# The passage from the last attention stage to the last linear layer: loads in steps, transposes of B inside the last product, batch 15 completed later

### What is the reference?

```python
# x, ctx: (16, 128, 1024) fp32, four stages
x = x + tanh(g_xattn[0]) * _L0_xattn_ref(_layernorm(x), ctx, ctx, ...)
x = x + tanh(g_ffn[0])   * _L0_ffn_ref(_layernorm(x), W, bias, A, Bf, coeffs, scales)
x = x + tanh(g_xattn[1]) * _L1_xattn_ref(_layernorm(x), ctx, ctx, ctx, ...)
x = x + tanh(g_ffn[1])   * _L1_ffn_ref(_layernorm(x), lora_A, lora_B, W, bias, lora_weights)

def _L1_xattn_ref(q, k, c, s, ...):
    qp = Wq @ instance_norm(q) + bq;  kp = Wk @ instance_norm(k) + bk;  sp = Ws @ s + bs_
    attn = softmax(qp.T @ kp)                      # 1024 x 1024 per batch
    mean, mean_sq = attn on sp, attn on sp * sp
    std = sqrt(relu(mean_sq - mean * mean))
    return instance_norm(c) * std + mean

def _L1_ffn_ref(x, lora_A, lora_B, W, bias, lora_weights):   # 8 adapters of rank 16
    return x @ W.T + bias + sum_n 2 * lora_weights[n] * (x @ lora_A[n].T) @ lora_B[n].T
```

### What does the change do?

W's rows are loaded two tiles at a time, each pair once its buffers come free, at heads 58, 59, 61 and 62, and no longer all eight at head 61. The factors come at head 58; B and A come at head 61, after the last head's transfers, and no longer at head 60, ahead of them. The transposes of B stand between the halves of the last head's product. In the last linear layer the slots of W rotate through four PSUM tiles, and the transposes run two slices ahead of the products. For batch 15, the root of the variance, the addition to X and the statistics move into the linear layer's block: its floored variance is kept in `std_last`, its context rows are loaded into `ctx_last`, and `complete_last` runs after VectorE's slices of W. The remaining parts of the diff split `load_lora` into `load_lora_factors`, `load_lora_b` and `load_lora_a`, pass the layer to `w_slot`, and name the gains of the context `ctx_gain`.

```diff
@@ -784,15 +805,17 @@
                           ALU.subtract).then_inc(L["S"]["b_tail"], 1)
 
 
-def w_slot(env, j):
+def w_slot(env, layer, j):
 
     work, turn, acc = env["work_ps"], env["turn_ps"], env["acc_ps"]
-    return (acc, work[1], turn, acc, work[0], work[1], turn, acc)[j]
+    if layer == 0:
+        return (acc, work[1], turn, acc, work[0], work[1], turn, acc)[j]
+    return (work[0], work[1], turn, acc)[j % 4]
 
...
@@ -935,6 +958,9 @@
                  "xn_done x_biased turned blocks_turned landed0 landed1 xt_head xt_tail mm x_new row_stats row_aggr row_kept pair_clear stored")
         S = {n: sem(n) for n in names.split()}
         landed = S["landed0"], S["landed1"]
+
+        known, head_at = (slice(0, NB), NT - 1) if layer == 0 else (slice(0, NB - 1), NT - 2)
+        std_last, ctx_last = env["last_rows"]
...
@@ -1003,20 +1029,30 @@
                 mm.then_inc(S["x_turned"], 1)
 
 
-            lora_products(pe, env, lora, 2)
-            for j in range(3, NT):
-                if j == 4:
-                    if layer == 0:
+            if layer == 0:
+                lora_products(pe, env, lora, 2)
+                for j in range(3, NT):
+                    if j == 4:
                         pe.wait_ge(S["x_tail"], 2)
                     else:
-                        pe.wait_ge(env["attention_sems"]["p_exp"], 8 * NB)
-                else:
-                    pe.wait_ge(S["w_tail"], {3: 1, 5: 2, 6: 3, 7: 4}[j])
-                turn_w(pe, env, lora, j, ident)
-                if j == NT - 1:
-                    pe.wait_ge(S["w_tail"], 5)
-                    turn(0, work_ps[0])
-                lora_products(pe, env, lora, j)
+                        pe.wait_ge(S["w_tail"], {3: 1, 5: 2, 6: 3, 7: 4}[j])
+                    turn_w(pe, env, lora, j, ident)
+                    if j == NT - 1:
+                        pe.wait_ge(S["w_tail"], 5)
+                        turn(0, work_ps[0])
+                    lora_products(pe, env, lora, j)
+            else:
+                pe.wait_ge(L["a_tail"], 1)
+                pe.wait_ge(L["b_tail"], 1)
+                for j in range(2, NT):
+                    if j >= 4:
+                        pe.wait_ge(S["w_tail"], j - 3)
+                    turn_w(pe, env, lora, j, ident)
+                    lora_products(pe, env, lora, j - 2)
+                pe.wait_ge(S["w_tail"], 5)
+                turn(0, work_ps[0])
+                for j in range(NT - 2, NT):
+                    lora_products(pe, env, lora, j)
 
             def body(b, par, first, last):
                 wait(pe, S["xt_tail"], b + 1)
@@ -1053,14 +1089,20 @@
                 wait(act, S["mm"], b - 1)
                 act.activation(grouped(xt[par][0]), by_tile(land[par]), ACT.Copy).then_inc(S["xt_head"], 1)
 
+            def roots(batches, done):
+                act.wait_ge(S["var_eps"], done)
+                act.activation(st[:, 2, batches], st[:, 1, batches], ACT.Sqrt).then_inc(S["root"], 1)
+
+            if layer == 1:
+                roots(known, 1)
+                act.activation(std_last, std_last, ACT.Sqrt).then_inc(AS["root"], 1)
             for j in range(NT):
-                if j == NT - 1:
+                if j == head_at:
                     head(0, 0, work_ps[0])
-                if j == 1:
-                    act.wait_ge(S["var_eps"], 1)
-                    act.activation(st[:, 2, :], st[:, 1, :], ACT.Sqrt).then_inc(S["root"], 1)
+                if j == 1 and layer == 0:
+                    roots(known, 1)
                 act.wait_ge(L["w_merged"], j + 1)
-                act.activation(wt[0][:, j, :], flat(w_slot(env, j)[:]), ACT.Copy).then_inc(S["w_head"], 1)
+                act.activation(wt[0][:, j, :], flat(w_slot(env, layer, j)[:]), ACT.Copy).then_inc(S["w_head"], 1)
@@ -1073,6 +1115,8 @@
                 act.activation(at, at, ACT.Square, bias=sums[:, 1:2], accum_out=sums[:, 2:3]).then_inc(AS["c_square"], 1)
 
             head(1, 1)
+            if layer == 1:
+                roots(slice(NB - 1, NB), 2)
             for b in range(2, NB):
                 landed_head(b, b % 2)
...
@@ -1094,6 +1138,8 @@
                     wait(dve, S["turned"], b)
                 else:
                     wait(dve, S["blocks_turned"], b - 2)
+                if isinstance(b, int) and b >= known.stop:
+                    dve.wait_ge(S["rstd_done"], 2)
...
@@ -1121,9 +1167,33 @@
                 dve.tensor_tensor(grouped(xt[par][1]), by_tile(land[par]), f32(grouped(xt[par][0])),
                                   ALU.subtract).then_inc(S["xt_tail"], 1)
 
+            def scales(batches, done):
+                dve.wait_ge(S["root"], done)
+                dve.reciprocal(st[:, 0, batches], st[:, 2, batches]).then_inc(S["rstd_done"], 1)
+
+            def variances(batches):
+                dve.tensor_scalar(st[:, 1, batches], mv[:, batches, 1], LN_EPS, None, ALU.add).then_inc(
+                    S["var_eps"], 1)
+
+            def complete_last():
+
+                b = NB - 1
+                dve.wait_ge(AS["root"], NB)
+                dve.wait_ge(AS["knf_loaded"], 16 * NB)
+                dve.scalar_tensor_tensor(ctx_last, ctx_last, env["c_sums"][:, b, 1:2], std_last, ALU.add,
+                                         ALU.mult).then_inc(AS["u_done"], 1)
+                dve.wait_ge(AS["u_done"], NB)
+                dve.scalar_tensor_tensor(X[:, b, :], ctx_last, env["ctx_gain"][:, b:b + 1], X[:, b, :], ALU.mult,
+                                         ALU.add).then_inc(AS["x_new"], 1)
+                updated_stats(dve, env, b, AS, mv)
+                dve.wait_ge(AS["row_kept"], NB)
+                variances(slice(b, NB))
...
+
             def body(b, par, first, left):
                 if first:
                     tail(1, 1)
+                    if layer == 1:
+                        scales(slice(NB - 1, NB), 2)
                 if left >= 2:
                     norm_x(b + 2)
                     turn_blocks(b + 2, par)
@@ -1142,19 +1212,20 @@
                 dve.tensor_tensor(x_wts[1][:], x_ps, f32(x_wts[0][:]), ALU.subtract).then_inc(S["x_tail"], 1)
                 dve.tensor_copy(env["x_raw"][:, 0:2], x_ps[:, 0:2]).then_inc(S["x_tail"], 1)
 
-            dve.tensor_scalar(st[:, 1, :], mv[:, :, 1], LN_EPS, None, ALU.add).then_inc(S["var_eps"], 1)
+            variances(known)
             for j in range(NT):
-                if j == NT - 1:
+                if j == head_at:
                     tail(0, 0, work_ps[0])
                     norm_x(1)
                 tail_w(j)
                 if j == 2:
-                    dve.wait_ge(S["root"], 1)
-                    dve.reciprocal(st[:, 0, :], st[:, 2, :]).then_inc(S["rstd_done"], 1)
+                    scales(known, 1)
                 if j == 3:
                     dve.wait_ge(S["rstd_done"], 1)
                     dve.wait_ge(S["bias_done"], 1)
                     norm_x(0)
+            if layer == 1:
+                complete_last()
             paired(dve, body, NB, outside=3)
 
 
...
@@ -1270,16 +1343,26 @@
                     load_ctx(b + 2)
                 if i == 0 and b >= 2:
                     load_ctx_again(b - 1)
-                if h == LAST - 3:
+                if h == LAST - 6:
+                    load_lora_factors(sp, env, 1)
+                if h == LAST - 5:
+                    sp.wait_ge(S["q_mm"], NB)
+                    load_w(sp, env, 1, (2, 3))
+                if h == LAST - 4:
+                    sp.wait_ge(S["sp_mm"], NB)
+                    sp.wait_ge(S["k_mm"], NB)
+                    load_w(sp, env, 1, (4, 5))
+                if h == LAST - 2:
                     sp.wait_ge(S["s_mm"], 2 * LAST + 2)
-                    load_lora(sp, env, 1, b_land[:])
-                if h == LAST - 2:
-                    sp.wait_ge(S["sp_mm"], NB)
-                    sp.wait_ge(S["q_mm"], NB)
-                    sp.wait_ge(S["k_mm"], NB)
+                    load_lora_b(sp, env, 1, b_land[:])
+                    sp.wait_ge(S["pv_mm"], LAST - 3)
+                    load_lora_a(sp, env, 1)
+                    load_w(sp, env, 1, (0, 1))
+                if h == LAST - 1:
                     sp.wait_ge(landed[0], 64 * 2 * NB)
-                    load_w(sp, env, 1)
-            load_ctx_again(NB - 1)
+                    load_w(sp, env, 1, (6, 7))
+            sp.wait_ge(lora["S"]["b_turned"], 1)
+            sp.dma_start(ctx_last, env["ctx_dram"][NB - 1]).then_inc(S["knf_loaded"], 16)
 
         @block.gpsimd
         def _(pool):
@@ -1410,21 +1493,15 @@
                 if i == 1 and 1 <= b + 1 < NB:
                     project_values(pe, env, turn_ps, ch, S["sp_mm"])
                 if h == LAST:
+                    weigh(h, range(NT // 2))
                     lora_turn_b(pe, lora, [turn_ps], ident)
-                if h >= 0:
+                    weigh(h, range(NT // 2, NT))
+                elif h >= 0:
                     weigh(h)
```

(48 more changed lines are left out.)

### What did one profiled run look like?

The page is one execution under the profiler, slowest core; times in us unless marked ns, Lnnn a source line. Parts: engine busy times, 40 slices in busy tenths (PEclk is TensorE's granted clock), DMA queues, the critical chain, the costliest instruction groups (busy, mean ns, idle before and its releaser), DMA issues. The chain is left out here.

```text
span 1687.6 us, 26835 instructions
## 1 busy us (share of the span) xinstructions
PE 1597.0 (95%) x10027; PEld 1423.4 (84%) x10027; DVE 1264.5 (75%) x1657; ACT 1024.5 (61%) x1620; POOL 794.0 (47%) x413
## 2 busy tenths in 40 slices
PE   5999999999999699999899999999999999689998
PEld 4889998999899687887699999999998999668887
DVE  3889998998998457776767887788777878466552
ACT  5787877788776424323677777777777776341110
POOL 2354445445444200000678888888887887600000
PEclk9999999999999899999999999999999999899999
DMA  8333233232323414331455677576666665704332
GB/s 307 84 81 87 63 88 100 64 82 78 93 64 89 124 37 125 99 99 50 107 125 138 141 144 147 146 141 141 138 155 135 147 148 128 212 13 112 94 93 75
DMA packets 146789, 189.71 MB, mean 112 GB/s; under 512 B 23408, under 2 KB 114672, under 8 KB 146672
## 3 DMA queue, kind: packets, MB, share of 16 engines
q1 hardware_dynamic: 146672, 188.17, 44.6%
HBM read 64.31 MB, written 8.45 MB: 43 GB/s over the span
## 5 line engine op out<-in xcount | busy, mean ns | idle before, releaser
L1305 POOL TENSOR_TENSOR x_pt_l<-x_pt_land,x_pt_h 128x1024 fp32r<-128x1024 f32 x128 | 305.0, 2404 | 122.5 <-ACT x_pt_h L1485 122.5
L1369 PE MATMUL acc<-x_pt_h,x_v_l 128*128 128x256 f32 x1024 | 291.4, 285 | 0.0
L1369 PE MATMUL acc<-x_pt_h,x_v_h 128*128 128x256 f32 x1024 | 290.7, 284 | 0.3 <-POOL x_pt_l L1305 0.3
L1369 PE MATMUL acc<-x_pt_l,x_v_h 128*128 128x256 f32 x1024 | 290.5, 284 | 0.0
L321 POOL TENSOR_TENSOR a_qs<-a_qs,a_qrec 128x1024 f32<-128x1024 f32 x64 | 121.9, 1905 | 285.8 <-DVE a_qrec L607 285.8
L1369 PEld LDWEIGHTS acc<-x_pt_h,x_v_h 128*128 128x128 f32 x1024 | 193.9, 189 | 3.2 <-POOL x_pt_l L1305 0.5
L1369 PEld LDWEIGHTS acc<-x_pt_l,x_v_h 128*128 128x128 f32 x1024 | 193.4, 189 | 2.6
L1369 PEld LDWEIGHTS acc<-x_pt_h,x_v_l 128*128 128x128 f32 x1024 | 193.7, 189 | 0.0
L1485 ACT ACTIVATE x_pt_h<-x_pt_land 128x1024 fp32r<-128x1024 f32 x128 | 128.3, 1050 | 82.0 <-PE acc L1369 59.6
L1564 DVE TENSOR_REDUCE x_smax<-work 128x1 f32<-128x1024 f32 x128 | 153.6, 1219 | 16.0 <-PE work L41 12.1
L1570 DVE STREAM_TRANSPOSE x_p<-x_p 128x1024 f32<-128x1024 f32 x128 | 156.5, 1237 | 9.8 <-ACT x_p L1478 2.6
(11 more groups left out here) (273 smaller groups left out, 4228.5 us busy)
## 6 DMA issues: line engine op xcount, KB each, us to landing
x_pt_land<-x_p SPq DMA_DIRECT2D x256, 256.0 KB, 4.9
a_qt<-a_qb SPq DMA_DIRECT2D x256, 128.0 KB, 2.7
f_lands<-f_blocks SPq DMA_DIRECT2D x112, 128.0 KB, 2.7
stage<-in_ctx SPq DMA_DIRECT2D x17, 512.0 KB, 4.1
X<-in_x SPq DMA_DIRECT2D x16, 512.0 KB, 12.7
w_rows<-in_L_ffn_W SPq DMA_DIRECT2D x16, 512.0 KB, 7.3
x_kn_f<-in_ctx SPq DMA_DIRECT2D x16, 512.0 KB, 6.1
x_rcp_all<-sums SPq DMA_DIRECT2D x64, 128.0 KB, 3.8
```

Source lines behind the costliest of these rows:

```text
L1305: pool.tensor_tensor(pt_l[h % 3][:, t], pt_land[h % 3][:, t], f32(pt_h[h % 2][:, t]), ALU.subtract).then_inc(S["pt_tail"], 1)
L1369: mm = pe.matmul(out, w[:, k, e, :], moving(x, k), start=k == 0 and e == 0 and n == 0, stop=k == NT - 1 and e == 1 and n == 2)
```

### What were the times without the change?

| | |
|---|---|
| median time | 1692.29 us |
| profiled execution | 1689.45 us, span 1687.6 us, mean clock of TensorE 0.988 |
| TensorE busy | 1597.0 us (95%) |
| VectorE, ScalarE, GpSimd busy | 1264.5 us (75%), 1024.5 us (61%), 794.0 us (47%) |
| 1440 to 1455 us: PE busy, share of the DMA engines | 14.17 us of 15, 0.65 to 1.08 |
| 1455 to 1465 us: PE busy, share of the DMA engines | 0.00 us of 10, 1.02 |
| 1465 to 1490 us: PE busy | 17.90 us of 25 |

### What did the forecast say?

The prediction took TensorE to bound the kernel wherever it has its operands, and to run dry in this passage. It summed 11.4 + 3.5 = 14.9 us, took off 0.5 us, and predicted 1678 us, range 1671 to 1685.

### What happened to the run time?

New time over old: 0.9952, so close to no change.

| | before | after |
|---|---|---|
| median of nine runs each | 1692.23 us | 1682.49 us |
| ratio of the times | | 0.9952, 95% interval 0.9937 to 0.9967 |
| profiled execution, span | 1689.45, 1687.6 us | 1688.65, 1686.7 us |
| TensorE busy | 1597.0 us | 1603.2 us |

The account below looks back on a forecast made before the run.

Parts of the forecast that it names:

- The sum: Whole passage from attention's end into the linear layer: 11.4 + 3.5 = 14.9 us won, less 0.5 us for W's early tiles.
- The last head's product starts 11.4 us earlier: TensorE, last attention head: blocks near 1452, subtraction done near 1458, so the product starts near 1458 and not 1469.3.
- 3.5 us won between that product and the linear layer: TensorE behind the last head's product: part of 6.9 us of waits and half-clock work saved, after floor and B's transposes.
- a wait of about 2.5 us at the end of the stage: End of the attention stage: it still ends behind the last variance and a floor, about 2.5 us after TensorE.
- Batch 15: Completing it (1.28 us twice, statistics, some 5 us of VectorE) fits under the linear layer's first product.
- Early tiles of W delaying the blocks by some 3 us, most of it hidden: Loads for heads 61 and 62: W's first four tiles may delay blocks some 3 us each; 0.5 us taken off.

### Why was the prediction right in its way and too large in size?

- **The main cause.** Before, TensorE stood for 13.27 us before the last head's product, because the transposes of B were queued ahead of it and GpSimd's scaling of B came late. Putting only the loads in the new order and the transposes inside that product, with batch 15 and the rest left as before, brought 8.27 of the 9.72 us that the traces show between the last exponential of the attention and the linear layer's product for batch 1 (1683.03 us, ratio 0.9968, interval 0.9951 to 0.9984; the whole change 1682.49 us, 0.9952, interval 0.9937 to 0.9967). That part of the reasoning held. The times alone say less: by the ratios these two parts brought 5.4 us and postponing batch 15 alone 4.6, and the intervals overlap, so that the first weighs more rests on the traces. Of its two halves the loads weigh more: with the old loads alone put back, 5.11 us of the gain went by the traces; with the transposes alone put back, 1.24 us: that kernel ended the product 5.2 us later, but it won back 1.2 by a shorter wait at the stage's end and 2.7 by opening the linear layer at the full clock.
- **The time.** 1682.5 us lies within the predicted 1671 to 1685, but 4.5 us above the forecast of 1678. The sum had 14.4 us, and 9.7 came. The chances, 0.86 for faster and 0.11 for a change within 0.5%, were too sure: the ratio gives 0.48%, with an interval of 0.33 to 0.63%, so that this time cannot be told to lie on either side of 0.5%.
- **"The last head's product starts 11.4 us earlier": 9.4 us came.** From the exponential to its first matmul it was 29.47 us and is 20.07. The transposes of B gave what they should: the product no longer stood 5.2 us behind the subtraction that makes its low halves. The term that was off is that subtraction, forecast to end 6 us earlier (near 1458 and not at 1464.1); it ended 4.2 us earlier. Some 0.8 us of this was a slip in the sum: blocks near 1452 and a subtraction near 1458 leave 6 us between them, where the trace of before has 6.8 (1457.35 to 1464.1) and the trace after has 6.8 as well. The other 1.1 us is the landing of the blocks: forecast 5.4 us earlier, measured 4.3 (17.48 to 13.19 us after the exponential). They were issued 1.2 us sooner and not 1.5, and the way from their first issue to ScalarE took 3.1 us less (12.45 to 9.33 us), not 3.9. When they were issued, 3.86 us after the exponential, the blocks of the head before were still on their way (taken up at 5.23 us, and at 2.56 us before the change), delayed by W's early tiles. How much of the miss that makes, no run shows. The Trainium skill says in "DMA: Bandwidth & Descriptors", section "Queues, rings and completion order", that an SDMA engine consumes its descriptors in ring order; by that rule, what is issued ahead is taken up ahead. The traces agree: with A and B ahead of them the blocks landed 17.48 to 17.78 us after the exponential (three kernels), with A and B behind them 13.19 to 14.19 (five).
- **"3.5 us won between that product and the linear layer": about 0.3 us came, and this is the step that failed.** From the product's first matmul to batch 1 it was 47.82 us and is 47.50. The prediction counted a wait of about 2.5 us at the end of the stage and gave no price to what follows it. The wait was 3.41 us, and behind it TensorE worked at a granted clock of 0.50 (1.2 of 2.4 GHz), so that eight transposes of W took 1.94 us and not 1.06. The kernel before had such a stretch too, behind its wait of 2.91 us for B's low part (eight transposes in 1.90 us), so the new wait only took its place. With the wait of 3.41 us filled by 26 matmuls whose result nobody uses, the clock stayed at 1.00, the way from the layer's opening to batch 1 took 32.00 us and not 34.76, and the kernel ran in 1679.94 us (ratio 0.9932 against 0.9952; the intervals overlap, so the 2.76 us rest on the traces). That is most of the 3.2 us missing here. The count of 3.5 us itself was sound where the clock stayed full: with only batch 15 postponed and the slots in the new order, the same stretch took 43.35 us, 4.5 less than before, and it did not hold the transposes of B, which the forecast put at 1 us.
- **Batch 15.** That completing it later would fit beside the linear layer's first product was right: its additions run there, and TensorE's wait before batch 1 stayed at 0.98 us. Alone, with the new order of slots, postponing it brought 4.45 us, with the layer opened at the full clock after a wait of 2.20 us. Together with the other parts it adds only 9.72 - 8.27 = 1.45 us, and 0.8 of these are that the last head's blocks landed later in the trace without it (14.01 against 13.19 us after the exponential). The parts alone sum to 12.72 us, 3.0 more than the whole. The half clock at the opening, which neither part had by itself, costs 2.7 us and can account for most of it. It is also bound to the new order on TensorE: with batch 15 put back into the stage and that order kept, TensorE stood 10.20 us at the stage's end, and 8.24 us of the gain went by the trace, 6.3 of them behind the last head's product and 1.9 by later blocks and a slower scaling of B ahead of its end (1687.67 us, 5.2 above the changed kernel; the interval of the ratio reaches to 1.0).
- **Early tiles of W delaying the blocks by some 3 us, most of it hidden,** was right in both parts: the blocks of the head before the last were taken up 2.67 us later and its product started 2.6 us later, and the delay hid, since TensorE still waited 1.44 us for the last head's low halves after it. Loading all of W behind the last blocks instead was not tried, so whether those early tiles cost or save something on balance is open.

### What carries over to other kernels?

When a wait is taken out of a passage, look at the wait that takes its place and at what TensorE does after it: here a wait of 3.41 us at a block's end cost another 2.8 us at the half clock, against a gain of 9.7. Issue the transfers that the next product needs ahead of those that only the next stage needs. An experiment that puts one part back into a changed order prices the pair, not the part; only each part alone showed that batch 15 was not the main cause.

### What did the runs show of the hardware that was not expected?

GpSimd's scaling of B and VectorE's addition to X (both 128 x 1024, both with two or more inputs from SBUF) delay each other, and the one that starts second pays. Changed kernel, timelines of GpSimd and VectorE: GpSimd first, VectorE 2.53 us instead of 1.27.

```profile
1470.47 1.90 POOL L765 TENSOR_TENSOR l_b_scaled<-x_b_land,fac 128x1024 f32<-128x1024 f32 x1
...
1470.92 2.53 DVE L1684 SCALAR_TENSOR_TENSOR X<-x_kn_f,x_raw,X 128x1024 f32<-128x1024 f32 x1
```

The kernel with the filled wait, the same views: VectorE first, GpSimd 2.81 us instead of 1.90, and TensorE's wait for the scaled B grew from 0.41 to 1.37 us.

```profile
1463.66 2.81 POOL L765 TENSOR_TENSOR l_b_scaled<-x_b_land,fac 128x1024 f32<-128x1024 f32 x1
...
1463.45 1.27 DVE L1690 SCALAR_TENSOR_TENSOR X<-x_kn_f,x_raw,X 128x1024 f32<-128x1024 f32 x1
```

The Trainium skill says in "SBUF — State Buffer", section "Who interferes with whom", that a VectorE instruction with two SBUF inputs contends with a GpSimd instruction that reads SBUF, and that the order of issue decides which of the two blocks. The rows agree: 0.45 us apart in one order, 0.21 us apart in the other, and each time the second ends about its usual length behind the end of the first (1.08 us for VectorE, 1.75 for GpSimd).

Waits of nearly the same length differed in what followed them. At the linear layer's opening eight transposes of W took 1.06 or 1.07 us at a clock of 1.00 after waits of 0.45 and 2.20 us (the latter in two kernels); after 3.41 and 10.20 us the clock was 0.50 in the next 2.5 us, and after 3.89 us it was 0.56. Ahead of the product of the head before the last it was otherwise. There a wait of 2.83 us in the changed kernel was followed from the third matmul on by starts 0.21 us apart and not 0.12. In the kernel with the transposes of B put back ahead of the last product, a wait of only 2.07 us was followed by 1.3 us at the full clock and then by 3.4 us at the half (timeline of TensorE and two stretches):

```profile
1454.69 0.39 PE L1452 MATMUL acc<-x_pt_h,x_v_h 128*128 128x256 f32 x1 [2.07 <-POOL x_pt_l L1388]
```

```profile
1454.50:1457.00 2.50, 2.31 (x15) 2.31 (x16) 0.15 (x1) 2.47 (x3) 0.13 (x1) 0.80 1.10 357
1457.00:1459.50 2.50, 2.50 (x14) 2.50 (x13) 1.41 (x4) 2.26 (x4) 0.77 (x1) 0.52 1.15 336
```

So the length of a wait alone does not tell what clock comes behind it; the granted clock has to be read there.
